# Order of the attention value products in an eight-core transformer kernel: two neighbouring key blocks taken together

## The chip, the cores and the metric

The kernel runs on one Trainium2 chip, on all 8 cores at once, with no exchange between them. Every core does the same amount of work on its own slice of the problem. The metric is the device time in microseconds (us) of the slowest core; lower is better.

## What is computed

The input `x` is 2 batches of 512 tokens with 128 features. Eight residual stages follow each other, each on a normed copy of `x`. Seven of them are of no concern here. The sixth stage is the one that the change touches. It is a four-layer causal transformer with 16 query heads, 4 key/value groups and 64 features to a head, and a mixture of 8 experts behind each attention:

```python
def _attention(x, wq, wk, wv, wo, cos, sin, causal_bias):
    ...
    q = q * c + _rot_half(q) * sn
    k = k * c + _rot_half(k) * sn
    ...
    scores = jnp.einsum('bhqd,bhkd->bhqk', q, k) / jnp.sqrt(jnp.asarray(HD, x.dtype))
    scores = scores + causal_bias
    attn = jax.nn.softmax(scores, axis=-1)
    out = jnp.einsum('bhqk,bhkd->bhqd', attn, v)
    out = out.transpose(0, 2, 1, 3).reshape(b, s, NH * HD)
    return out @ wo
...
for l in range(L):
    res = x
    h = _rms(x, ln1_w[l])
    h = _attention(h, wq[l], wk[l], wv[l], wo[l], cos, sin, causal_bias)
    x = jnp.clip(res + h, -100.0, 100.0)
    res = x
    h = _rms(x, ln2_w[l])
    h = _moe(h, wr[l], wg[l], wu[l], wd[l])
    x = jnp.clip(res + h, -100.0, 100.0)
```

## The kernel before

Four cores share a batch. In layers 0 to 2 each core computes all 512 tokens of its batch, as 4 tiles of 128 in two halves; in layer 3 it computes only the 128 tokens that it will write out.

**Sweeps and blocks.** Attention is cut into 52 sweeps (`SWEEPS`). A sweep is one group of 4 heads and one tile of 128 queries; it walks over the tiles of 128 keys that those queries may see. A pair (sweep, key tile) is a block; there are 136 blocks (`BLOCKS`, numbered through, and `FIRST_BLOCK[i]` is the first block of sweep i). In the first half of a layer the sweeps have 2 and 1 blocks by turns, in the second half 4 and 3 by turns. In layer 3 all four sweeps have 4.

**What a sweep does, step by step.**
- `rows(i, pair)`: TensorE computes scores with the queries on the partitions, for two heads at a time, into PSUM banks 0 and 1 (L1357, and L1367 or L1361 for the causal part). `max(i, pair)`: VectorE takes the row maxima from them (L2284). Where a sweep has 3 or 4 key tiles, both pairs use the same two banks, so `rows(i, 1)` has to wait until `max(i, 0)` has been read. `shift(i)`: GpSimd lays the maxima out beside the queries (L1026).
- `block(b)`: TensorE computes the scores of block b again, with the keys on the partitions and the shift added, into bank 2 or 3 by turns (`score_block`, L1385, L1387 or L1389, L1392). `probs(b)`: ScalarE takes the exponential into one of 4 buffers (L1761).
- `values(b)`: TensorE multiplies the probabilities with the values and a column of ones (`block_values`, L1417), into bank 5 or 6 by the sweep's number. The trace shows 16 small matmuls for each block, each with a weight load of its own.
- `normalise(i)`: VectorE divides by the sums when the last block's values are there (L2291, L2295). `turn(i)`: TensorE transposes the result (L1425). `out(i)`: ScalarE copies it away (L1767).
- In between, TensorE projects queries, keys and values of other groups (`project`, L1076 to L1078 and L1327). VectorE (L2256, L2257), GpSimd (L1013, L1014), ScalarE (L1752, L1753) and VectorE again (L2272) rotate them and split them in two parts.

**The order of the work.** Nothing is scheduled at run time. `transformer_steps()` gives every step a slot, a number in units of about one block, and sorts all steps by it. Each engine runs its own steps in exactly that order and waits on semaphores where a step needs another engine's result. `attend` gives out the slots of the sweeps. In it, `block(b)` stands 1.86 slots ahead of block b's own slot, `probs(b)` 1.79 ahead, and `values(b)` 0.2 behind. `values` is a step of TensorE alone, so no other engine's order depends on its slot.

Before the change TensorE's order is thus `block(b+2)`, `values(b)`, `block(b+3)`, `values(b+1)`, with rows, turns and projections between them. `FILL` adds a few dummy matmuls ahead of named steps, among them one ahead of `values(3)`.

Of the kernel before, what the change touches and what calls it, by code (L numbers as in the profile page):

```python
# [58 lines left out]
FIRST_BLOCK = [min(b for b, (i, _) in enumerate(BLOCKS) if i == s) for s in range(len(SWEEPS))] + [len(BLOCKS)]  # L59
# [59 lines left out]
def transformer_steps():  # L119
# [7 lines left out]
    def at(slot, part, *key):  # L127
        steps.append((slot, part, key))
# [27 lines left out]
    def attend(start, sweeps, ready):  # L156

        base = FIRST_BLOCK[sweeps[0]]
        for i in sweeps:
            first, last = start + FIRST_BLOCK[i] - base, start + FIRST_BLOCK[i + 1] - 1 - base  # L160
            for pair in range(2):
                slot = max(first - ROWS_LEAD, ready[SWEEPS[i][1]]) + 0.7 * pair
                at(slot, "rows", i, pair)
                at(slot + 0.3, "max", i, pair)
            at(slot + 0.66, "shift", i)
            at(last + 0.88, "normalise", i)
            at(last + 1.21, "turn", i)
            at(last + 1.62, "out", i)
            if SWEEPS[i][0] == LAST:
                at(last + 2.9, "own_wo", i)  # L170
                at(last + 1.63, "own_add", i)
            for b in range(FIRST_BLOCK[i], FIRST_BLOCK[i + 1]):
                at(start + b - base - LEAD + 0.06, "block", b)
                at(start + b - base - LEAD + 0.13, "probs", b)
                at(start + b - base + 0.2, "values", b)
        return start + FIRST_BLOCK[sweeps[-1] + 1] - base

    def route(slot, l, h):
# [12 lines left out]
    def experts(slot, l, h):  # L191

        for e in range(NE):
            at(slot + e, "up", l, h, e)
            at(slot + e + 0.33, "silu", l, h, e)
            at(slot + e + 1.08, "gate", l, h, e)
            at(slot + e + 1.7, "down", l, h, e)
            at(slot + e + 2.42, "weigh", l, h, e)
        at(slot + NE + 1.59, "add_moe", l, h)
        return slot + NE  # L200
# [152 lines left out]
    start = 0  # L353
# [9 lines left out]
    for l in range(LAST):  # L363
# [22 lines left out]
        start = attend(middle, sweeps[NG * TPH:], ready)  # L386
# [5 lines left out]
    start = experts(start + 7.09, LAST - 1, 1) + 2.56  # L392
# [8 lines left out]
    for g in range(NG):  # L401
        project_group(start + 2.35 + 1.76 * g, 2.65, LAST, g, 1)
        ready.append(project_group(start + 3.33 + 2.66 * g, 0.4, LAST, g, OWN_HALF) + 0.45)
    end = attend(start + 9.54, layer_sweeps(LAST), ready)
    normed(end + 2.84, LAST, 1, OWN_HALF)
    route(end + 12.49, LAST, OWN_HALF)
# [2225 lines left out]
```

## Time and profile before

| | us |
|---|---|
| median of 3 runs | 813.35 |
| lowest and highest run | 807.6 and 814.76 |
| profiled execution, its own device time | 806.42 |
| its span on the slowest core (core 7) | 804.6 |
| spans of the eight cores | 798.9 to 804.6 |
| TensorE matmuls busy | 676.8 (84% of the span) |
| TensorE weight loads busy | 549.8 (68%) |
| VectorE busy | 518.9 (64%) |
| ScalarE busy | 344.5 (43%) |
| GpSimd busy | 272.1 (34%) |

All rows are of core 7 in one profiled execution. PE stands for TensorE's matmuls, PEld for its weight loads, DVE for VectorE, ACT for ScalarE, POOL for GpSimd. Busy time of PE is the union of overlapping matmuls, whose ends are modelled, so a better measure of what a step costs TensorE is the time from its first start to the first start of the next step. The attention of the transformer lies between 232 and 262 us and between 303 and 405 us (layer 0's two halves and layer 1's first), 458 and 552 us, 605 and 661 us, and 720 and 750 us (layer 3).

### The profile page before, as it was taken

The page shows a single profiled execution, that of the slowest core. Times are in us where ns is not written, and L with a number is a line of the kernel's source. Part 1 is how long each engine was busy: PE and PEld are TensorE (multiplying, and loading weights), DVE is VectorE, ACT ScalarE, POOL GpSimd, SP SyncE. Part 2 cuts the span into 40 slices and gives each one's busy share as a digit, 9 for nine tenths or more (in the row PEclk, how much of TensorE's full clock was granted, in tenths as well). Part 3 has the DMA queues.
Part 4 walks back from the last instruction along what each step waited for, and adds up shares of the span by engine and source line. Part 5 has one row for each costly group of instructions (what it writes and reads, how often), then busy time and mean ns, then how long its engine had stood idle before and what let it go on. Part 6 is the DMA issues. An engine that isn't in the chain of part 4 may idle for free.

```text
span 804.6 us, 15962 instructions; the slowest of 8 cores (798.9 to 804.6 us)
## 1 busy us (share of the span) xinstructions
PE 676.8 (84%) x5857; PEld 549.8 (68%) x5857; DVE 518.9 (64%) x1432; ACT 344.5 (43%) x741; POOL 272.1 (34%) x387
## 2 busy tenths in 40 slices
PE   2978798368779789798999897999989898789778
PEld 2867575236757777566899675688977677556668
DVE  3544655866786596865769788675987644574353
ACT  2222165023535454644545566543555542244331
POOL 6223451221464054545402465450054420242000
PEclk9986998659969899899999999999999999799979
DMA  7200000002050000000022000001400002700130
GB/s 202 87 1 1 0 2 1 0 0 86 1 173 12 1 24 1 25 1 2 29 79 82 21 13 13 2 28 26 134 24 13 13 2 89 238 15 2 38 121 4
DMA packets 13285, 32.29 MB, mean 40 GB/s; under 512 B 2917, under 2 KB 6143, under 8 KB 13082
## 3 DMA queue, kind: packets, MB, share of 16 engines
q1 hardware_dynamic: 13210, 31.28, 12.6%
q8 instruction: 48, 0.79, 0.4%
q14 instruction: 27, 0.22, 0.1%
HBM read 31.21 MB, written 0.07 MB: 39 GB/s over the span
## 4 chain that ended last, share of the span: by engine, by line
PE 59%; DVE 17%; issue 12%; POOL 6%; ACT 5%; DMA 1%; SPq 0%; POOLq 0%; DVEq 0%; ACTq 0%
PE psum L1417 5%; PE psum L1484 4%; PE psum L1076 4%; PE psum L1078 4%; PE psum L1077 4%; PE psum L1510 3%; PE psum L1357 3%; DVE negmax L2284 3%; PE psum L1444 3%; DVE q_parts L2272 3%; PE psum L1055 3%; PE psum L1385 2%; PE psum L1392 2%; PE psum L1153 2%; POOL rot_cos L1014 2%
## 5 line engine op out<-in xcount | busy, mean ns | idle before, releaser
L1761 ACT ACTIVATE probs_block<-psum 128x512 f32<-128x512 f32 x136 | 80.7, 597 | 97.5 <-PE psum L1392 96.4
L1417 PEld LDWEIGHTS psum<-v_ones,probs_block 128*64 128x64 f32 x2176 | 76.9, 141 | 47.2 <-issue 42.6
L2284 DVE TENSOR_REDUCE negmax<-psum 128x2 f32<-128x1024 f32 (+3 forms) x104 | 87.8, 848 | 30.4 <-PE psum L1367 13.0
L1026 POOL TENSOR_TENSOR q_shift<-ident,negmax 64x256 fp32r<-64x256 f32 x104 | 66.7, 641 | 113.1 <-issue 65.8
L1417 PE MATMUL psum<-v_ones,probs_block 128*64 128x65 f32 x2176 | 95.5, 232 | 0.0
L1013 POOL TENSOR_TENSOR rot_sin<-rot_sin,rope 128x256 f32<-128x256 f32 x80 | 60.8, 760 | 84.3 <-DVE rot_sin L2257 83.1
L2272 DVE TENSOR_TENSOR q_parts<-rot_cos,q_parts 64x256 fp32r<-64x256 f32 (+1 forms) x112 | 61.4, 548 | 17.6 <-ACT q_parts L1753 15.9
L1357 PE MATMUL psum<-k_high,q_parts 128*128 128x512 f32 (+3 forms) x208 | 61.2, 378 | 13.6 <-DVE negmax L2284 7.6
L1014 POOL TENSOR_TENSOR rot_cos<-rot_cos,rot_sin 128x256 f32<-128x256 f32 (+1 forms) x88 | 65.0, 738 | 6.9
L1385 PE MATMUL psum<-q_parts,k_high 128*128 128x512 f32 x136 | 63.5, 467 | 3.4 <-DVE y L2328 2.6
L1392 PE MATMUL psum<-q_shift,k_low 128*128 128x512 f32 x136 | 59.5, 438 | 1.1 <-POOL q_shift L1026 1.1
L1752 ACT CAST q_shift<-rot_cos 64x256 fp32r<-64x256 f32 (+1 forms) x112 | 43.5, 389 | 39.4 <-POOL rot_cos L1014 38.2
L1076 PE MATMUL psum<-x_high,w_high 128*128 128x256 f32 x192 | 59.0, 307 | 0.3 <-issue 0.3
L1006 POOL TENSOR_TENSOR rstd<-var_eps,half_power 128x2 f32<-128x2 f32 (+1 forms) x15 | 10.3, 686 | 139.6 <-DVE var_eps L2138 139.6
L1077 PE MATMUL psum<-x_high,w_low 128*128 128x256 f32 x192 | 55.3, 288 | 0.0
L1078 PE MATMUL psum<-x_low,w_high 128*128 128x256 f32 x192 | 55.2, 287 | 0.0
L1865 ACT ACTIVATE sil<-psum 128x512 f32<-128x512 f32 x48 | 28.7, 597 | 59.2 <-PE psum L1078 59.0
L1484 PE MATMUL psum<-stream,hmo 128*128 128x128 f32 x384 | 51.8, 278 | 2.3 <-DVE hmo L2319 2.3
L1357 PEld LDWEIGHTS psum<-k_high,q_parts 128*128 128x128 f32 x208 | 34.9, 207 | 22.4 <-issue 14.9
L1484 PEld LDWEIGHTS psum<-stream,hmo 128*128 128x128 f32 x384 | 47.0, 192 | 3.3 <-DVE hmo L2319 3.2
L2319 DVE TENSOR_TENSOR hmo<-psum,sil 128x512 f32<-128x512 f32 x48 | 33.0, 686 | 22.3 <-ACT sil L1865 19.8
L2256 DVE TENSOR_TENSOR rot_cos<-psum,rope 128x256 f32<-128x256 f32 x80 | 33.6, 420 | 18.7 <-PE psum L1078 17.8
(385 smaller groups left out, 1619.3 us busy)
## 6 DMA issues: line engine op xcount, KB each, us to landing
stream<-in_expert_w SPq DMA_DIRECT2D x32, 384.0 KB, 3.5
stream<-in_expert_w SPq DMA_DIRECT2D x8, 768.0 KB, 7.5
aw<-in_attn_w SPq DMA_DIRECT2D x16, 224.0 KB, 2.6
wo_sb<-in_wo SPq DMA_DIRECT2D x4, 512.0 KB, 3.2
rope<-in_rope SPq DMA_DIRECT2D x1, 1024.0 KB, 4.8
nv_space<-in_nvw SPq DMA_DIRECT2D x1, 768.0 KB, 10.7
work<-in_l1wq SPq DMA_DIRECT2D x1, 512.0 KB
work<-in_l1wk SPq DMA_DIRECT2D x1, 512.0 KB
```

Of the source, the lines that this page charges most:

```text
L1014: pool.tensor_tensor(to_c, to_c, to_s, ALU.add).then_inc(rope_done, 1)
L1076: pe.matmul(to, w[0], x_high[:, cols], start=True, stop=False)
L1077: pe.matmul(to, w[1], x_high[:, cols], start=False, stop=False)
L1078: return pe.matmul(to, w[0], x_low[:, cols], start=False, stop=True)
L1357: pe.matmul(to, q_parts[:, g, 2 * pair + e, query_cols_in_half(l, qt)], k_high[:, g, 0:n], start=e == 0 or not pair_in_bank(i), stop=False)
L1385: pe.matmul(to, k_high[:, g, tok(kb)], q, start=True, stop=False)
L1392: pe.matmul(to, k_low[:, g, tok(kb)], q_shift[:, g, :, query_cols_in_half(l, qt)], start=False, stop=True).then_inc(block_full, 1)
L1417: mm = pe.matmul(bank[5 + i % 2][mine, h * VC:(h + 1) * VC], probs_block[:, b % PBUFS, tok(h)][:, mine], v_ones[:, g, kb, :], start=first ...
L1484: mm = pe.matmul(bank[output_bank(l, h, e, n)][:, tok(t)], hmo[:, n % 2, c * HS + t * P:c * HS + (t + 1) * P], stream[:, e, 2 * FF2 + c * ...
L1761: nc.scalar.activation(probs_block[:, b % PBUFS, :], bank[2 + b % SBUFS], ACT.Exp).then_inc(block_exp, 1)
L2272: ins = nc.vector.tensor_tensor(head[other], rotary(rot_c, slot, l, h, j)[mine], head[mine].bitcast(F32), ALU.subtract)
L2284: nc.vector.tensor_reduce(negmax[:, i % 3, 2 * pair:2 * pair + 2], scores, AX.X, ALU.max, negate=True).then_inc(max_done, 1)
```

## The change

The slot of `values(b)` grows by 0.99 for every block that has an odd number of blocks of its sweep still behind it, that is whose distance to the end of the sweep is even. It then stands at b + 1.19, just ahead of `values(b+1)` at b + 1.2. The last block of a sweep never moves. In a sweep of 4 blocks the first and the third are put off, in a sweep of 3 the second, in a sweep of 2 the first, in a sweep of 1 none.

```diff
@@ -172,7 +172,7 @@
             for b in range(FIRST_BLOCK[i], FIRST_BLOCK[i + 1]):
                 at(start + b - base - LEAD + 0.06, "block", b)
                 at(start + b - base - LEAD + 0.13, "probs", b)
-                at(start + b - base + 0.2, "values", b)
+                at(start + b - base + 0.2 + (0.99 if (FIRST_BLOCK[i + 1] - b) % 2 == 0 else 0), "values", b)
         return start + FIRST_BLOCK[sweeps[-1] + 1] - base
 
     def route(slot, l, h):
```

Nothing else differs. The instructions are the same in number and shape, and only TensorE's order changes: `block(b+2)`, `block(b+3)`, `values(b)`, `values(b+1)`.

## Rows read from the trace of the kernel before

**Rows 1.** Page of the profile: chain that ended last, by engine; and costliest groups, line L1417.

```profile
PE 59%; DVE 17%; issue 12%; POOL 6%; ACT 5%; DMA 1%; SPq 0%; POOLq 0%; DVEq 0%; ACTq 0%
...
L1417 PEld LDWEIGHTS psum<-v_ones,probs_block 128*64 128x64 f32 x2176 | 76.9, 141 | 47.2 <-issue 42.6
```

**Rows 2.** Timeline of PE, 655.5 to 660.5 us: start, us, instruction.

```profile
656.96 0.40 PE L1389 MATMUL psum<-causal_block,ident_r 128*128 128x512 f32 x1
657.20 0.39 PE L1392 MATMUL psum<-q_shift,k_low 128*128 128x512 f32 x1
657.51 0.69 PE L1417 MATMUL psum<-v_ones,probs_block 128*64 128x65 f32 x16
658.13 0.44 PE L1425 MATMUL psum<-ident,attn_out 128*128 128x128 f32 x2
658.50 1.15 PE L1417 MATMUL psum<-v_ones,probs_block 128*64 128x65 f32 x32
659.58 0.39 PE L1076 MATMUL psum<-x_high,aw_high 128*128 128x256 f32 x1
```

**Rows 3.** Timeline of PE: values of two blocks together, layer 3 and layer 1.

```profile
747.84 1.15 PE L1417 MATMUL psum<-v_ones,probs_block 128*64 128x65 f32 x32
...
401.83 1.31 PE L1417 MATMUL psum<-v_ones,probs_block 128*64 128x65 f32 x32
```

**Rows 4.** Timeline of PEld, 657 to 660.5 us.

```profile
657.51 0.55 PEld L1417 LDWEIGHTS psum<-v_ones,probs_block 128*64 128x64 f32 x16 [0.36 <-issue]
```

**Rows 5.** Waits of PE over the whole span: us in total, times, longest.

```profile
PE psum L1425 <- DVE attn_out L2295: 14.9, 17, 3.3
...
PE psum L1357 <- DVE negmax L2284: 7.6, 14, 1.1
PE psum L1076 <- DVE rot_sin L2257: 6.0, 3, 3.4
```

**Rows 6.** Timeline of all engines, 497.2 to 502.9 us: around values(68).

```profile
498.46 0.69 PE L1417 MATMUL psum<-v_ones,probs_block 128*64 128x65 f32 x16
498.55 1.21 DVE L2284 TENSOR_REDUCE negmax<-psum 128x2 f32<-128x1024 f32 x1
...
499.90 0.70 PE L1357 MATMUL psum<-k_high,q_parts 128*128 128x512 f32 x2 [0.75 <-DVE negmax L2284]
...
504.37 0.44 PE L1425 MATMUL psum<-ident,attn_out 128*128 128x128 f32 x2 [0.95 <-DVE attn_out L2295]
```

**Rows 7.** Timeline of PE: other waits directly behind a single block's values.

```profile
238.82 0.39 PE L1076 MATMUL psum<-x_high,aw_high 128*128 128x256 f32 x1 [3.37 <-DVE rot_sin L2257]
...
627.49 0.70 PE L1357 MATMUL psum<-k_high,q_parts 128*128 128x512 f32 x2 [0.84 <-DVE negmax L2284]
```

**Rows 8.** Timeline of PE: waits of turn behind four-block sweeps, and what follows.

```profile
335.45 0.69 PE L1425 MATMUL psum<-ident,attn_out 128*128 128x128 f32 x2 [2.95 <-DVE attn_out L2295]
...
336.92 1.14 PE L1417 MATMUL psum<-v_ones,probs_block 128*64 128x65 f32 x16
...
340.21 1.14 PE L1417 MATMUL psum<-v_ones,probs_block 128*64 128x65 f32 x16
...
354.10 0.44 PE L1425 MATMUL psum<-ident,attn_out 128*128 128x128 f32 x2 [1.73 <-DVE attn_out L2295]
```

**Rows 9.** Timeline of PE, 466 to 473 us: values(57) and values(58) at full clock.

```profile
469.62 0.69 PE L1417 MATMUL psum<-v_ones,probs_block 128*64 128x65 f32 x16
...
471.47 0.69 PE L1417 MATMUL psum<-v_ones,probs_block 128*64 128x65 f32 x16
```

**Rows 10.** Windows: stretch, us, busy us and count of PE, PEld, DVE, ACT, POOL; PEclk, DMA, GB/s.

```profile
355.50:359.00 3.50, 3.50 (x27) 2.69 (x24) 1.02 (x2) 0.73 (x2) 0.00 (x0) 0.51 0.00 0
...
492.00:513.00 21.00, 19.28 (x220) 14.86 (x218) 14.64 (x35) 11.02 (x24) 10.12 (x15) 1.00 0.01 2
513.00:560.00 47.00, 45.91 (x509) 37.43 (x508) 29.35 (x91) 22.87 (x50) 17.92 (x27) 1.00 0.04 13
```

**Rows 11.** Timeline of PE, 314 to 316 us: projections behind values(17).

```profile
314.68 0.39 PE L1076 MATMUL psum<-x_high,aw_high 128*128 128x256 f32 x1
```

## The prediction

> **What bounds the kernel now.** I read the chain that ended last first. TensorE holds 59% of it and VectorE 17% [rows 1], so in most stretches a microsecond of TensorE's time is a microsecond of the kernel. Then I read TensorE's waits. In attention it mostly waits for VectorE: 14.9 us at the turns, 7.6 us at the rows, 6.0 us at projections [rows 5]. Elsewhere it runs through, with 45.91 of 47 us busy in one such stretch [rows 10]. So the change acts where TensorE is the bound, and what it saves ahead of a turn that waits anyway is swallowed. The third view is the timeline. There the cost of a step is read from start to start.
>
> **What a block's values cost alone and in a pair.** Alone: the last score matmul (L1392) starts at 657.20, the values at 657.51 and the next step at 658.13 [rows 2]. That is 0.31 + 0.62 = 0.93 us from L1392 to the next step. Without values in between, a matmul of 512 columns is followed by the next after 0.24 us (656.96 to 657.20) [rows 2]. The block therefore costs 0.93 - 0.24 = 0.69 us where it stands alone. Behind another block's values: 32 matmuls last 1.15 us where 16 last 0.69 [rows 2], so the second block adds 0.46 us. The same 1.15 stands once more in layer 3 [rows 3]. The saving of a pair is 0.69 - 0.46 = 0.23 us. Of this, 0.07 is the slow entry (0.31 against 0.24) and 0.16 is the cost of leaving.
>
> The other end of this price: where the two blocks belong to different sweeps, 32 matmuls last 1.31 us [rows 3] and the second adds 0.62, which saves only 0.07. I take 0.23, because all new pairs lie within one sweep, as the two with 1.15 do. The 1.31 has another bank, and its second block has a turn's copy to wait for.
>
> The entry is slow because the weights come late: TensorE's loads stand idle for 0.36 us ahead of the values, and the first load starts with its matmul, at 657.51 [rows 4]. Over all blocks this idle time is 42.6 us [rows 1]. The Trainium skill, TensorE: Matmul & The Clock Gate, step-by-step part, has weight loads pulled ahead of running matmuls where row groups don't conflict or a background buffer is free. Were that so at this entry, a pair would save 0.16 instead of 0.23 and the sum below would be some 2 us smaller; the idle 0.36 us speaks against it here.
>
> **How many pairs.** Sweeps of 4 blocks hold 2 pairs, of 3 and 2 one. A layer of the first three has 4 + 12 = 16 pairs, layer 3 has 8: 56 in all. Two exist already, by an accident of the slots (658.50 and 747.84) [rows 2, 3], which leaves 54.
>
> **What else moves.** The values are TensorE's alone, so no other queue changes its order, and no DMA moves. On TensorE, `block(b+3)`, and often rows, a turn or projections, now pass `values(b)` and come up to 0.69 us earlier. A new wait for the probabilities isn't possible: `values(b)` now stands behind `block(b+3)`, which itself waits for `probs(b+1)`. ScalarE's `probs(b+4)` needs the buffer of block b, but it also waits for `block(b+4)`, which stands behind `values(b)`. The last block of a sweep, on which `normalise` waits, keeps its place; it comes earlier by what the pairs save. The dummy matmul ahead of `values(3)` moves with it, at no cost that I count.
>
> **Where the values were cover.** This is the price. VectorE takes the maxima of `rows(30, 0)` in 1.21 us, from 498.55; `values(68)`, from 498.46, runs meanwhile; then TensorE waits another 0.75 us until `rows(30, 1)` may start at 499.90 [rows 6]. With the change `values(68)` stands behind those rows and behind block 71. The rows still start when VectorE is done, the wait grows by 0.69, and the values come later, at 0.46 us. The pair costs 0.46 instead of saving 0.23. I went through all 54 this way, with the release of each step that passes. Nine are of this kind: `values` 0, 3, 14, 19, 28, 61, 68, 101, 108. The waits of 3.37 and 0.84 us belong to 0 and 101 [rows 7]. Five more (21, 43, 54, 83, 94) have rows behind them that started within 0.1 us of their release; they cost about 0.4 each. In the other 40 the steps that pass had 0.6 us or more in hand, turns among them.
>
> **What is swallowed.** After four-block sweeps in layers 0 to 2 the turn waits for VectorE, which is still busy with rotated queries: 2.95 and 1.73 us in two cases [rows 8], 0.95 in a third [rows 6]. Sixteen pairs lie right ahead of such a turn (sweeps 10, 12, 14, 24, 26, 28, 40, 42): 8 of the 40 and 8 of the 14. Neither their savings nor their costs reach the end. What remains:
> - 32 pairs that save: 32 x 0.23 = 7.4 us
> - 4 full losses of cover (0, 3, 14, 108): 4 x 0.46 = 1.8 us
> - 2 partial ones (43, 83): 2 x 0.4 = 0.8 us
> - projections that pass values at the head of VectorE's long stretches: the one at 314.68 now starts up to 0.62 us earlier [rows 11], and with it the rotation that ends in the wait of 2.95 us. The same can happen in three stretches; I take 0.3 us each beyond the pair's own 0.23, together 1 us.
>
> The sum is 7.4 - 1.8 - 0.8 + 1.0 = **5.8 us saved**. Against the profiled execution (806.42 us, span 804.6) that makes 800.6. That execution lies 6.9 us below the median, 813.35, and below the lowest run. The change is as large in either, so I put it against the median: 813.35 - 5.8 = **807.5 us**. The median of the new kernel's runs may itself fall anywhere in a band like that of before, 807.6 to 814.76.
>
> **Rivals.**
>
> *All of it arrives.* TensorE's savings ahead of a waiting turn are not lost if VectorE's queue is itself driven by rows and projections that now come earlier. For: the projections and rows that pass. Against: VectorE's own run of rotations. Then 54 x 0.23 = 12.4 us count in full, with the cover lost in 14 places made good: 801 us.
>
> *Lost cover also costs clock; slower.* After the waits of 2.95 and 1.73 us TensorE is at its lower level, 1.2 GHz: the granted clock is 0.51 from 355.5 to 359 [rows 10], and a block's values last 1.14 us instead of 0.69 [rows 8, 9]. From one block's values to the next it is 3.29 us (336.92 to 340.21) [rows 8] against 1.85 at 2.4 GHz (469.62 to 471.47) [rows 9], so a low stretch of 3.5 us costs 1.5. The waits of 0.75 and 0.84 us become 1.44 and 1.53, close to 1.73, and those at 14, 61 and 108 also grow by 0.69. If all five lead to a low stretch, that costs 7.5 us and the kernel is 1.7 us slower: 815 us. It decides from four such stretches on. Against it: waits of 0.95 and 0.75 us lie in a stretch at clock 1.00 [rows 6, 10]. The Trainium skill, Perfetto Trace Analysis, section Matmuls, asks that independent groups rotate through PSUM banks so that the emptying of one overlaps the next. Here both pairs of rows share two banks, the values were the overlap, and the trace agrees with its 0.75 us.
>
> *The pairs don't do it.* If the second block costs 0.62 as across sweeps, the savings are 32 x 0.07 = 2.2 us and the losses of cover 4 x 0.62 + 2 x 0.55 = 3.6 us, with 1 us for the projections: 813.7 us. Only the two pairs with 1.15 us speak against it.
>
> **How the numbers follow.** Chances: forecast 0.48, all of it 0.28, clock 0.14, no pairs 0.10. A measurement of this kernel can tell about 1%, or 8 us. The forecast with its own spread of 4 us either way falls below 805.2 us in about one case in five; the first rival nearly always does; the slow one reaches 821.5 only if two or three more stretches fall. That gives faster by over 1% 0.35, within 1% 0.57, slower 0.08. The range goes from the full saving, with runs like the lower ones of before (801 less 1.5), to the clock rival with a microsecond on top: 799.5 to 816.
>
> **What would show it.** Values of the same sweep in groups of 32 of about 1.15 us, 56 of them. PEld's idle time "issue" ahead of L1417 down from 42.6 us to some 23. PE's busy time at L1417 hardly lower. Waits of L1357 for the maxima up from 7.6 to about 13 us, in the places named. Waits of the turns for VectorE about as before or a little longer. Clock in 492 to 513 us still 1.00; if it has fallen, the clock rival is at work. Groups of 1.31 us would show the third rival. I am wrong if the turns' waits shrink much (then more arrives), or if the waits for probabilities, which I put at nothing, appear.

## The result, and the profile after

The change makes the kernel 1.1% faster. The median of six runs is 804.09 us (797.18 to 806.51), against 812.85 us for six runs of the kernel before beside them (807.6 to 814.76). The ratio is 0.9886 with a 95% interval of 0.9848 to 0.9924. The two medians differ by 8.8 us, the ratio makes it 9.3, and the prediction had 5.8. In a second comparison the ratio is 0.9869 (0.9848 to 0.9891). Sign and range held. As the rest shows, the sum does not hold term by term. Here and below a median is over all runs of a kernel, while a ratio leaves out runs in a slow state, in which the cores of a die run at a lower clock and the time is some per cent longer.

The page of the profiled execution, slowest core (core 1), has these lines for the values' weight loads and matmuls, to be set against [rows 1].

```profile
L1417 PEld LDWEIGHTS psum<-v_ones,probs_block 128*64 128x64 f32 x2176 | 72.9, 143 | 28.5 <-issue 22.6
...
L1417 PE MATMUL psum<-v_ones,probs_block 128*64 128x65 f32 x2176 | 83.7, 231 | 0.0
```

The idle time "issue" ahead of the values' loads fell from 42.6 to 22.6 us: about half of the entries into a block's values are gone. TensorE's waits, to be set against [rows 5], are those of core 7 of the kernel after, the core that all rows of before are from:

```profile
PE psum L1357 <- DVE negmax L2284: 15.8, 18, 2.0
...
PE psum L1425 <- DVE attn_out L2295: 12.2, 13, 2.9
```

The rows wait 8.2 us longer in all (7.6 before) and the turns 2.7 us less (14.9 before).

**The stages.** The time of the whole kernel varies by several microseconds from run to run, too much to find a place in it. I cut each core's attention into stages, from the first start of a stage's first score matmul (L1385) to the first start of its last block's values (L1417). The first halves of layers 1 and 2 overlap the stage ahead of them and are counted from its end. Both fences are of core 7. The columns are stretch, length, busy time and count of PE, PEld, DVE, ACT, POOL, then the granted clock, DMA share and GB/s. In order: first and second half of layer 0, first half of layer 1, second half, first half of layer 2 (left out in the first fence), second half, layer 3, and all that follows it. The kernel before:

```profile
230.16:260.14 29.98, 25.67 (x266) 19.30 (x266) 22.41 (x61) 15.34 (x34) 15.06 (x23) 0.90 0.37 124
299.96:375.88 75.92, 65.43 (x644) 49.07 (x644) 52.51 (x121) 39.88 (x89) 36.43 (x51) 0.89 0.03 7
375.88:402.46 26.58, 26.36 (x316) 21.60 (x315) 18.64 (x64) 13.45 (x31) 12.24 (x19) 1.00 0.07 22
453.33:523.25 69.92, 62.82 (x653) 46.33 (x653) 52.77 (x123) 41.74 (x92) 35.81 (x51) 0.95 0.03 8
...
600.67:659.01 58.34, 53.90 (x605) 39.53 (x607) 37.48 (x87) 32.01 (x67) 23.77 (x35) 0.97 0.04 10
713.33:748.36 35.03, 33.89 (x352) 21.34 (x352) 17.00 (x43) 16.09 (x38) 9.46 (x17) 1.00 0.01 1
748.36:804.58 56.22, 43.29 (x332) 40.05 (x328) 24.01 (x90) 14.70 (x31) 2.15 (x5) 0.88 0.18 58
```

The kernel after:

```profile
225.63:254.96 29.33, 24.48 (x266) 19.11 (x267) 22.38 (x61) 15.25 (x34) 15.06 (x23) 0.90 0.38 127
295.12:365.65 70.53, 59.58 (x645) 46.48 (x646) 51.99 (x121) 40.07 (x90) 35.96 (x51) 0.93 0.03 8
365.65:391.31 25.66, 25.11 (x320) 21.30 (x318) 18.16 (x64) 12.68 (x31) 12.48 (x19) 1.00 0.07 22
442.28:511.17 68.89, 59.63 (x654) 46.31 (x655) 51.88 (x123) 41.72 (x93) 35.65 (x52) 0.95 0.03 8
511.17:536.82 25.65, 25.10 (x321) 21.30 (x318) 18.16 (x64) 12.70 (x31) 12.48 (x19) 1.00 0.08 23
587.78:645.20 57.42, 49.16 (x605) 38.44 (x607) 37.17 (x87) 31.49 (x67) 23.80 (x35) 1.00 0.04 10
699.07:732.16 33.09, 31.98 (x353) 21.03 (x352) 17.02 (x43) 16.34 (x38) 9.47 (x17) 1.00 0.01 1
732.16:793.03 60.87, 48.47 (x332) 44.93 (x328) 24.18 (x90) 14.69 (x31) 2.15 (x5) 0.76 0.17 53
```

Two things are to be seen. More than half of the gain lies in one stage, layer 0's second half: 75.92 to 70.53 us. And in that stage the clock column moved too, from 0.89 to 0.93. The clock has two levels, 2.4 and 1.2 GHz. A mean of 0.89 over 75.92 us makes some 17 us at the lower one, a mean of 0.93 over 70.53 us some 10. Without rounding it is 16.9 and 10.2 us. But the low stretches were not simply fewer. Behind the turns of the middle of the stage they are gone, while the one at the stage's start grew from 3.4 to 6.8 us and one of 3.4 us came up 28.6 us into the stage.

The next table has the medians over the eight cores beside what the prediction's terms come to in each stage. Its own working gives those: pairs that save at 0.23, less the lost cover that it counted, plus 0.3 for one stretch of projections in each second half.

| stage | before | after | saved | forecast |
|---|---|---|---|---|
| layer 0, first half | 29.98 | 29.33 | 0.65 | -0.5 |
| layer 0, second half | 75.89 | 70.53 | **5.36** | 1.0 |
| layer 1, first half | 26.59 | 25.63 | 0.96 | 0.3 |
| layer 1, second half | 69.92 | 68.86 | 1.06 | 1.7 |
| layer 2, first half | 26.53 | 25.64 | 0.89 | 0.3 |
| layer 2, second half | 57.74 | 58.80 | -1.06 | 1.2 |
| layer 3 | 35.04 | 33.08 | 1.96 | 1.6 |

What follows layer 3 is 1 to 2 us longer in these two profiles. On some cores the granted clock reads 0.81 for tens of microseconds late in a run. I call this the late fall. On core 7 of the kernel after it adds some 3 us to what follows layer 3. On cores 0 and 1 it begins before layer 3, which then takes 37.0 us instead of 33.1, and what follows takes 61.6. For layer 3 and what follows it I used the cores without the late fall.

The late fall matters for the whole time. In the first profile of the kernel before no core has it, in its second four cores do. In the first profile of the kernel after, cores 6 and 7 have it behind layer 3 only, and cores 0 and 1, where it begins earlier, set the time: their spans are 802.6 and 802.8 us, those of the other six 788.8 to 795.6. The one of its six runs in which no core's mean clock is below 0.90 is the fastest, 797.18 us. So a few microseconds between two medians can be the share of runs with the late fall, and only the stages show what an order of the work is worth.

### The profile page after: what moved, and what is told of

Its sections match the earlier page's. It is cut to its first block, busy times and chain, and to the rows that moved or that the text cites. A ratio compares the mean times of both kernels' runs of the same rounds, so it can differ in the third digit from the quotient of the medians.

```text
span 802.8 us, 15962 instructions; the slowest of 8 cores (788.8 to 802.8 us)
## 1 busy us (share of the span) xinstructions
PE 671.3 (84%) x5857; PEld 556.9 (69%) x5857; DVE 515.9 (64%) x1432; ACT 342.2 (43%) x741; POOL 271.4 (34%) x387
## 4 chain that ended last, share of the span: by engine, by line
PE 61%; DVE 16%; issue 11%; POOL 6%; ACT 5%; DMA 0%; SPq 0%; POOLq 0%; DVEq 0%; ACTq 0%
PE psum L1417 6%; PE psum L1484 5%; PE psum L1076 4%; PE psum L1078 4%; PE psum L1077 4%; PE psum L1510 4%; PE psum L1357 3%; PE psum L1055 3%; PE psum L1444 3%; DVE negmax L2284 3%; DVE q_parts L2272 3%; PE psum L1385 2%; PE psum L1392 2%; PE psum L1153 2%; POOL rot_cos L1014 2%
## 5 line engine op out<-in xcount | busy, mean ns | idle before, releaser
L1761 ACT ACTIVATE probs_block<-psum 128x512 f32<-128x512 f32 x136 | 80.4, 598 | 97.1 <-PE psum L1392 95.5
L2284 DVE TENSOR_REDUCE negmax<-psum 128x2 f32<-128x1024 f32 (+3 forms) x104 | 87.6, 848 | 20.5 <-PE psum L1367 10.2
L1417 PEld LDWEIGHTS psum<-v_ones,probs_block 128*64 128x64 f32 x2176 | 72.9, 143 | 28.5 <-issue 22.6
L1417 PE MATMUL psum<-v_ones,probs_block 128*64 128x65 f32 x2176 | 83.7, 231 | 0.0
L1357 PE MATMUL psum<-k_high,q_parts 128*128 128x512 f32 (+3 forms) x208 | 58.6, 365 | 21.8 <-DVE negmax L2284 15.9
L1385 PE MATMUL psum<-q_parts,k_high 128*128 128x512 f32 x136 | 63.9, 470 | 4.2 <-DVE y L2328 2.6
L1014 POOL TENSOR_TENSOR rot_cos<-rot_cos,rot_sin 128x256 f32<-128x256 f32 (+1 forms) x88 | 64.6, 735 | 6.9
L1392 PE MATMUL psum<-q_shift,k_low 128*128 128x512 f32 x136 | 60.6, 446 | 1.1 <-POOL q_shift L1026 1.1
```

The costliest lines, as they stand in the source:

```text
L1014: pool.tensor_tensor(to_c, to_c, to_s, ALU.add).then_inc(rope_done, 1)
L1357: pe.matmul(to, q_parts[:, g, 2 * pair + e, query_cols_in_half(l, qt)], k_high[:, g, 0:n], start=e == 0 or not pair_in_bank(i), stop=False)
L1385: pe.matmul(to, k_high[:, g, tok(kb)], q, start=True, stop=False)
L1392: pe.matmul(to, k_low[:, g, tok(kb)], q_shift[:, g, :, query_cols_in_half(l, qt)], start=False, stop=True).then_inc(block_full, 1)
L1417: mm = pe.matmul(bank[5 + i % 2][mine, h * VC:(h + 1) * VC], probs_block[:, b % PBUFS, tok(h)][:, mine], v_ones[:, g, kb, :], start=first ...
L1761: nc.scalar.activation(probs_block[:, b % PBUFS, :], bank[2 + b % SBUFS], ACT.Exp).then_inc(block_exp, 1)
```

## The experiments

Each edit is to the line of the diff or to the table `FILL`. Times are medians; a ratio is against runs of the kernel before on the same chip.

**1. Passed, but not joined.** The first block's values fall behind rows, turns and projections, but stand just ahead of `block(b+3)`, so that score matmuls remain between the two blocks' values.

```diff
-at(start + b - base + 0.2, "values", b)
+at(start + b - base + 0.2 + (0.9 if (FIRST_BLOCK[i + 1] - b) % 2 == 0 else 0), "values", b)
```

> The values that the change puts off are put off by 0.90 slots instead of 0.99, so they pass the same rows, turns and projections but stop ahead of the next block's scores and do not touch the values of their neighbour (51 of the 56 pairs are not joined). Theory (joining saves 0.23 us a pair): the joined kernel's gain is missing; the stages lose 0.23 us for each pair against the changed kernel, 0.9 us in the first halves, about 2.5 in the second halves, 1.6 in layer 3, and the time is about that of before, 810 to 815 us. Rival (what helped is that rows, turns and projections come earlier, whatever the values do): within 3 us of the changed kernel, 802 to 807 us, and the 5 us of layer 0's second half are still there.

Measured: 818.3 us, ratio 1.0029 (1.0001 to 1.0057). Layer 3 is back at 35.04 us, the first halves of layers 1 and 2 at 26.73. So the saving in these stages belongs to the joining: 1.10 us for 4 pairs in a first half is 0.27 each, 1.96 us for the 7 new pairs of layer 3 is 0.28. The whole time is above the 810 to 815 us that I expected. The rows' waits were 17.9 us on the slowest core, so moving the values away costs cover with or without joining.

The second halves show both terms apart. Layer 2's takes 59.98 us, at clock 1.00 on seven of the eight cores. At the same clock the kernel before takes 57.72 and the kernel after 57.42. Passing alone thus costs 2.26 us there, of which 2.0 are the rows' waits (3.8 us before on core 5, 5.8 here on core 0), and joining brings back 2.56. In layer 1's second half joining is worth as much, 71.40 against 68.86 us, both at a clock of 0.95 on most cores. Layer 0's second half takes 74.05 us with 13.7 us at the lower clock, so 1.8 of the 5.36 us saved there come without any joining. Core 0 in layer 2's second half:

```profile
599.91:659.89 59.98, 52.71 (x606) 39.88 (x608) 37.23 (x87) 31.55 (x67) 23.83 (x35) 1.00 0.04 9
```

**2. Joined the other way.** The second block's values are brought forward to stand behind the first's, which stays where it was. Cover for the rows behind the first block stays, and the last block of a sweep comes early.

```diff
+at(start + b - base + 0.2 - (0.995 if (FIRST_BLOCK[i + 1] - b) % 2 == 1 and b > FIRST_BLOCK[i] else 0), "values", b)
```

> The same pairs are joined from the other side: the second block's values come forward by one block, directly behind the first's, and the first stays where it was (55 pairs). TensorE's saving for joining is the same; nothing is taken from in front of the rows that wait for maxima, but 0.46 us of values is added there. Theory (joining saves 0.23 us a pair, and cover lost at the rows cost part of it): the wait of the rows for the maxima is at or below the 7.6 us of before instead of 15.8, and the kernel is as fast as the changed one or up to 4 us faster, 799 to 805 us. Rival (the earlier rows and projections are the gain): slower than the changed kernel by 3 us or more, 807 to 813 us. A second rival is that the values now wait for their own probabilities; then waits of L1417 for L1761 of several us appear and the kernel is slower than before.

Measured: 817.83 us, ratio 1.0072 (1.0027 to 1.0117), slower, though the pairs are there. The waits on its slowest core (core 5):

```profile
PE psum L1425 <- DVE attn_out L2295: 20.6, 16, 4.1
PE psum L1357 <- DVE negmax L2284: 14.7, 19, 1.8
```

The rows wait nearly as long as in the kernel after, and the turns 8 us longer. The first half of layer 1 takes 28.00 us on core 7, 1.4 more than before. This refutes what I expected of it. Layer 0's second half, at 71.4 us (median), is 4.5 us shorter than before even so, at a clock of 0.96 on core 7. Where the joined pair stands decides as much as that it is joined. My reading is that the values brought forward push rows and projections back and feed VectorE late, while values put off let these through; no run separates this from other causes.

**3. Layer 0's second half alone.** Only blocks 12 to 39 are changed.

```diff
+at(start + b - base + 0.2 + (0.99 if (FIRST_BLOCK[i + 1] - b) % 2 == 0 and 12 <= b < 40 else 0), "values", b)
```

> Only the pairs of layer 0's second half (blocks 12 to 39) are joined, 12 of 56. Theory (the gain there, 5.35 us in the traces of before and after, is some 2 us of values and some 3 us of TensorE's clock, which is low for 10.2 instead of 16.9 us there): this stage alone gives 5 us again and the other stages are as before, 807 to 809 us. Rival (the clock of this stage differs from run to run and owes nothing to the order): the stage gives 1 to 3 us, 810 to 812 us.

Measured: 806.45 us, ratio 0.989 (0.9841 to 0.9938). That is as much as the change itself, from 12 of 54 pairs. The interval of 4 us either way leaves room for the 2 or 3 us that the other stages save. The stage itself became 5.69 us shorter (median over cores). Core 0:

```profile
297.71:367.88 70.17, 57.96 (x644) 45.57 (x646) 51.97 (x121) 40.04 (x90) 36.12 (x51) 0.95 0.03 8
```

One core of the kernel before (core 6) happened to have the same clock of 0.95 in this stage, and shows what the pairs do without it:

```profile
300.64:372.62 71.98, 61.61 (x644) 46.09 (x644) 52.12 (x121) 39.86 (x89) 36.31 (x51) 0.95 0.03 8
```

At equal mean clock the change saves 71.98 - 70.17 = 1.8 us here. The rest, up to the 75.89 us of the other cores, I put down to the clock. This is an estimate, as the low stretches of these two cores lie in different places of the stage.

**4. The clock alone.** The order of before, with 8, 4 and 4 dummy matmuls (bf16, 512 columns) in the waits ahead of the turns of sweeps 10, 12 and 14. Nothing is joined.

```diff
+("turn", 10): 8, ("turn", 12): 4, ("turn", 14): 4,
```

> The order of before, with 8, 4 and 4 dummy matmuls of 512 columns ahead of turns 10, 12 and 14, where TensorE waits 2.95, 1.73 and 1.75 us for VectorE and its clock is low afterwards. No values are joined. Theory (part of the gain in layer 0's second half is the clock): the low stretches behind these turns go away, the stage has 7 us of low clock or less instead of 16.9, and it is 3 to 4 us shorter than before without any joining: 808 to 810 us. Rival (the clock there is a consequence and costs nothing, because VectorE is the bound): the stage stays at 75.9 us, within 1 us.

Measured: 803.09 us, ratio 0.9846 (0.9819 to 0.9872), as much as the change itself. The wait of 2.95 us [rows 8] on core 7 now looks like this, in the timeline of PE:

```profile
330.30 0.69 PE L1417 MATMUL psum<-v_ones,probs_block 128*64 128x65 f32 x16
330.91 1.90 PE L1055 MATMUL psum<-ident_bf 128*128 128x512 bf16 x8
333.92 0.44 PE L1425 MATMUL psum<-ident,attn_out 128*128 128x128 f32 x2 [1.10 <-DVE attn_out L2295]
...
336.81 0.69 PE L1417 MATMUL psum<-v_ones,probs_block 128*64 128x65 f32 x16
```

The turn comes no earlier: 3.62 us behind the start of the values (330.30 to 333.92), and 3.63 before (331.82 to 335.45). But the work behind it runs at full speed. From the turn to the second block's values it is 2.89 us (333.92 to 336.81), and in [rows 8] 4.76 us (335.45 to 340.21). So 1.87 us come from 1.9 us of dummy work in a wait that was there anyway. The stage:

```profile
298.43:369.07 70.64, 63.77 (x661) 46.06 (x661) 52.31 (x121) 39.86 (x89) 36.07 (x50) 0.98 0.03 8
```

**5. Joined, with dummies too.** The change plus 4 dummy matmuls ahead of one projection, 4, 3 and 4 ahead of the same turns, and 8 ahead of the turn of sweep 26.

```diff
+("project", 0, 3, 1, 1): 4, ("turn", 10): 4, ("turn", 12): 3, ("turn", 14): 4, ("turn", 26): 8,
```

> The changed kernel with dummy matmuls of 512 columns in its five long waits: 4 ahead of the projection that waits 1.96 us, 4, 3 and 4 ahead of turns 10, 12 and 14, 8 ahead of turn 26. Theory (joining and the clock are two separate gains in layer 0's second half): the stage has 3.4 us of low clock or less and takes 68 to 69.5 us, shorter than joined alone (70.5) and than filled alone (70.65); layer 1's second half loses its 3.4 us of low clock and 0.5 to 1 us. 800 to 803 us. Rival (the stage is bound by VectorE once the clock is up, so joining adds nothing to the fill): it stays at 70.2 to 70.7 us.

Measured: 802.89 us, ratio 0.9871 (0.9796 to 0.9946): no better than without them, against expectation. On core 7 the stage takes 71.77 us at a clock of 0.93, where the kernel after needs 70.53 at the same mean clock. The dummies cost more than a microsecond there and didn't lift the clock. The low stretches say why there was nothing to win: on core 7 they lie 1.3 to 8.1 and 28.6 to 32.0 us into the stage, at the same places in both kernels. None of them stands behind the turns that were filled. On cores 3 and 5 at a clock of 0.98 the stage takes 70.6 us, and core 3 of the kernel after has 69.19 at that clock. Layer 1's second half takes 69.8 us at a clock of 0.98, against 68.9 at 0.95 without dummies. So a higher mean clock doesn't always mean a shorter stage.

**6 and 7. Some pairs left apart.** If lost cover is what rows pay for, leaving apart the pairs whose values covered them should win the price back. First all nine of second halves that have rows behind the first block:

```diff
+at(start + b - base + 0.2 + (0.99 if (FIRST_BLOCK[i + 1] - b) % 2 == 0 and b not in (14, 21, 28, 54, 61, 68, 94, 101, 108) else 0), "values", b)
```

> The changed kernel with nine of its pairs left apart: 14, 21, 28, 54, 61, 68, 94, 101, 108, the values behind which rows wait for maxima. The other 47 pairs stay joined. The prediction's theory (a pair that loses its cover costs 0.46 us instead of saving 0.23, unless a later wait swallows it): TensorE's wait for the maxima falls from 15.8 to about 8 us, layer 2's second half gets 0.7 us shorter, layer 0's 0.7, layer 1's nothing to 0.5: 802 to 803.5 us. Rival (rows that come earlier bring VectorE forward, so these pairs cost nothing or even save their 0.23): the second halves are as in the changed kernel or up to 1 us longer each, 804 to 807 us.

Measured: 807.75 us, ratio 0.9875 (0.9825 to 0.9925). On its slowest core (2) the rows' waits fell to 10.4 us (12.4 on core 7), and those of the turns rose to 16.0. Layer 1's second half takes 68.30 us at clock 1.00 on six cores and 68.8 at 0.95 on two, which is what the joined kernel has at 0.95; so its gain may be the clock alone. Layer 2's is 58.25 us against 58.80, both at 0.97. Layer 0's lost: 73.60 us on core 7, at a clock of 0.88:

```profile
296.95:370.55 73.60, 62.53 (x644) 49.17 (x646) 52.09 (x121) 40.20 (x90) 36.45 (x52) 0.88 0.03 8
```

So layer 0 was left joined in the next kernel, and only six were apart:

```diff
+... and b not in (54, 61, 68, 94, 101, 108) else 0), "values", b)
```

> The changed kernel with six pairs left apart, those of the second halves of layers 1 and 2 behind whose first values rows wait for maxima (54, 61, 68, 94, 101, 108). In the run with nine left apart those two halves took 68.3 and 58.2 us against 68.9 and 58.8 when joined, while layer 0's second half lost 3 us; here it keeps all its pairs. Theory (the price of cover is real where TensorE's clock is not touched): layer 0's second half 70.5 us, layer 1's 68.3, layer 2's 58.2, the whole about 1.1 us faster than the changed kernel, 802 to 804 us. Rival (the clock of each stage depends on when it begins, so the parts don't add up): one of the three stages is off by over 1 us.

Measured: 803.77 us, ratio 0.9803 (0.9777 to 0.9829). This is the lowest ratio here, below both intervals of the change itself, which begin at 0.9848; but those are other comparisons, and the interval of experiment 4 (0.9819 to 0.9872) overlaps it. How much of the difference is the order is not shown. The fastest run is 797.15 us, and that of the change 797.18. Of the three stages forecast, layer 1's second half is unchanged at 68.89 us where 68.3 was expected, and layer 2's takes 56.75 (median), 1.5 less than expected, as seven cores are at clock 1.00. So the parts did not add up as I had them. What the order gives for certain is 0.7 us in layer 2's second half. The two orders at `values(101)`, in the timeline of core 7, TensorE's rows alone. The kernel after, joined:

```profile
611.29 0.39 PE L1392 MATMUL psum<-q_shift,k_low 128*128 128x512 f32 x1
...
613.99 0.70 PE L1357 MATMUL psum<-k_high,q_parts 128*128 128x512 f32 x2 [1.96 <-DVE negmax L2284]
...
615.29 1.15 PE L1417 MATMUL psum<-v_ones,probs_block 128*64 128x65 f32 x32
616.84 0.39 PE L1385 MATMUL psum<-q_parts,k_high 128*128 128x512 f32 x1
```

Left apart:

```profile
613.52 0.40 PE L1392 MATMUL psum<-q_shift,k_low 128*128 128x512 f32 x1
...
613.85 0.69 PE L1417 MATMUL psum<-v_ones,probs_block 128*64 128x65 f32 x16
...
616.22 0.70 PE L1357 MATMUL psum<-k_high,q_parts 128*128 128x512 f32 x2 [1.13 <-DVE negmax L2284]
...
617.53 0.69 PE L1417 MATMUL psum<-v_ones,probs_block 128*64 128x65 f32 x16
618.61 0.40 PE L1385 MATMUL psum<-q_parts,k_high 128*128 128x512 f32 x1
```

From L1392 to the next block's first score matmul it is 5.55 us joined (611.29 to 616.84) and 5.09 apart (613.52 to 618.61): the 0.46 us of the prediction. The stage takes 56.71 us against 57.42, both at clock 1.00. The wait of 0.84 us that the kernel before has at this place [rows 7] is 1.96 joined and 1.13 apart. The Trainium skill, Perfetto Trace Analysis, section Matmuls, wants independent matmul groups to rotate through PSUM banks so that the emptying of one overlaps the next group. Here both pairs of rows share two banks, and these waits for the emptying agree with it.

**8. Six of the nine that the prediction counted as full losses.** Left apart are its four that count (0, 3, 14, 108), and 28 and 68, which it had as swallowed.

```diff
+... and b not in (0, 3, 14, 28, 68, 108) else 0), "values", b)
```

> The changed kernel with pairs 0, 3 (layer 0's first half), 14, 28 (its second half), 68 and 108 (one each in layers 1 and 2) left apart. The prediction priced each of 0, 3, 14 and 108 at 0.46 us joined and 0.23 us saved if it had no wait, and called 28 and 68 swallowed. So by it, left apart, the first half of layer 0 is 0.9 us shorter than joined (29.33), layer 2's second half 0.5 shorter (58.8), layer 1's unchanged (68.9). Rival (what passes the values starts VectorE earlier, so that the wait moves forward with it): the first half of layer 0 is longer than joined, up to 29.98 as before, and layer 2's second half unchanged or longer.

Measured in one run: 800.1 us. On core 7 the second half of layer 2 takes 56.94 us at clock 1.00, against 57.42: 0.48 for `values(108)`, as priced. Layer 1's second half is unchanged (68.9, both at a clock of 0.95), so `values(68)` is swallowed, as forecast. Layer 0's first half, however, takes 29.25 us against 29.33, where 0.9 was expected. In the timelines of PE on core 7, from the rows ahead of `values(0)` to `values(2)` and on to the turn of sweep 3, first joined (the kernel after), then apart:

```profile
228.72 0.33 PE L1357 MATMUL psum<-k_high,q_parts 128*128 128x128 f32 x2
...
239.83 0.69 PE L1417 MATMUL psum<-v_ones,probs_block 128*64 128x65 f32 x16
...
247.67 0.44 PE L1425 MATMUL psum<-ident,attn_out 128*128 128x128 f32 x2
```

```profile
227.71 0.33 PE L1357 MATMUL psum<-k_high,q_parts 128*128 128x128 f32 x2
...
238.32 0.69 PE L1417 MATMUL psum<-v_ones,probs_block 128*64 128x65 f32 x16
...
244.41 0.41 PE L1312 MATMUL psum<-ident,xn 128*128 128x128 f32 x2 [0.43 <-DVE xn L2144]
...
246.58 0.44 PE L1425 MATMUL psum<-ident,attn_out 128*128 128x128 f32 x2
```

The joined kernel needs 11.11 us for the first part, the other 10.61: `values(0)` costs 0.50, as priced. For the second part it is 7.84 against 8.26: joining `values(3)` saves 0.42 where 0.46 was charged. The wait of 0.43 us for `xn` is there only where the pair is apart. The sign of that place was wrong.

Layer 0's second half fell into three patterns over the cores of this one run: 68.6 us on four cores (clock 0.98), 73.6 on three, 71.6 on one.

**9. The price of a joint by itself.** The change plus one dummy matmul for each of four pairs: between the two blocks' values in layer 1's first half (and in the eight pairs of layer 3), ahead of the pair in layer 2's. The two first halves take the same time in the kernel after (25.66 and 25.65 us), so the difference is the price of breaking up a pair.

```diff
+("values", b): 1   # b = 41, 44, 47, 50 and 121, 123, ..., 135: between
+("values", b): 1   # b = 80, 83, 86, 89: ahead
```

> The changed kernel with one dummy matmul of 512 columns a pair: between the two blocks' values in the first half of layer 1 (4 pairs) and in layer 3 (8 pairs), but ahead of the pair in the first half of layer 2 (4 pairs). The two first halves are alike otherwise (25.63 us each). Theory (leaving and entering the values costs 0.23 to 0.28 us, which joining saves): ahead costs the matmul alone, 4 x 0.22 = 0.9 us, 26.5 us; between costs this and the joint, 4 x (0.22 + 0.25) = 1.9 us, 27.5 us; layer 3 goes from 33.08 to about 36.8 us. Rival (what is saved is the wait for semaphores ahead of each block's values or the passing of other steps, not the change of shape): both first halves take the same, 26.5 us, and layer 3 about 34.9.

Measured on core 4, first halves of layers 1 and 2, and layer 3:

```profile
365.13:392.68 27.55, 27.00 (x324) 22.03 (x322) 17.83 (x64) 12.79 (x31) 12.56 (x19) 1.00 0.07 21
513.33:539.90 26.57, 26.02 (x324) 21.66 (x322) 17.89 (x64) 12.72 (x31) 12.47 (x19) 1.00 0.06 22
702.08:738.40 36.32, 35.41 (x360) 22.32 (x358) 17.11 (x43) 16.46 (x38) 9.47 (x17) 1.00 0.01 1
```

A dummy ahead costs 0.92 / 4 = 0.23 us, one between 1.89 / 4 = 0.47. Breaking up a pair costs 0.24 us with every other step in its place. The prediction had 0.23 from two timeline rows. In layer 3 a dummy between costs 36.32 - 33.08 = 3.24 us, over 8 that is 0.40, where 0.46 was expected. In its timeline on core 4 a broken pair takes 1.56 us from its first values to the next step (710.39 to 711.95), and a joined one 1.08 in the kernel after (706.77 to 707.85). That is 0.48 again, so a part of it vanishes in waits of that stage. The kernel's own time, 813.87 us in the profiled run, is set by cores 6 and 7 with their late fall.

**10 and 11. Both kernels once more.** Unchanged copies.

> The changed kernel once more, for a second profile. If the clock in layer 0's second half follows from the order, its low stretches there are again some 10 us or less on most cores and the stage is 70.5 us; if it is chance, they differ from the first profile as much as from before.

> The kernel before once more, for a second profile. If the clock in layer 0's second half follows from the order, most cores again have 16.8 us of low clock there and the stage is 75.9 us; if it is chance, the stage is anywhere between 72 and 76.

Measured: 805.22 us (ratio 0.9869) and, in one run, 814.98. Layer 0's second half takes 70.53 and 75.88 us (medians over the cores), with the same 10.2 and 16.9 us at the lower clock as the first time. So in this stage the clock follows the order of the work on most cores: before, 14 of 16 cores have 16.8 or 16.9 us, and the other two 6.8 and 20.5; after, 15 of 16 have 10.2 (three of them at other places, at 71.8 us) and one has 3.4. In the other stages it is less fixed. Layer 2's second half had clock 1.00 on five cores in the first profile of the kernel before, and 0.97 on all eight in the second, at 58.22 us.

## Why the prediction was right in sign and range, and where its steps missed

**The price of a pair: right.** 0.23 us was forecast, 0.24 measured directly (experiment 9), 0.27 to 0.28 in whole stages (experiment 1). A saving of 0.07, as for a pair across sweeps, would have been the third rival; it is out. The Trainium skill, TensorE: Matmul & The Clock Gate, section Step-by-step: what each phase is for, has weight loads pulled ahead of running matmuls where the row groups don't conflict or the load goes to the background buffer. With that at the entry into the values a pair would have saved 0.16; the measured 0.24, with the idle loads of [rows 4], speaks against such a pull-ahead there. Which of its conditions is missing, no run shows.

**The number of pairs: right.** Core 7 has 53 runs of 32 small matmuls and 3 of 48 (a pair with another sweep's block behind it), so 56 pairs.

**The busy time of L1417: wrong.** I said that it would hardly fall; on the pages of the two kernels it fell from 95.5 to 83.7 us. The busy time of a group counts its ramp at both ends, and 16 matmuls alone (0.69) and 32 together (1.15) already showed that half the groups take 0.23 x 54 = 12.4 us less of it. I had the numbers and didn't apply them.

**The cover: the mechanism right, its size and reach not.** At `values(0)`, 101 and 108 it costs 0.46 to 0.50 us, as forecast (though I had 101 as swallowed). At `values(3)` the sign was wrong, and in the first halves of layers 1 and 2, where I charged 0.4 us each for 43 and 83, the four pairs save 0.96 and 0.89 us, which is all of 4 x 0.23. In layer 2's second half it is the other way round: I charged 0.46 us, and passing costs 2.26 (experiment 1). At the place of [rows 6], where I said the wait would grow by 0.69 us, it grew by 0.10. First core 7 before, then after, VectorE and TensorE:

```profile
497.66 0.96 DVE L2265 TENSOR_TENSOR k_low<-rot_cos,k_high 64x256 fp32r<-64x256 f32 x1
...
498.14 0.40 PE L1392 MATMUL psum<-q_shift,k_low 128*128 128x512 f32 x1
```

```profile
486.16 0.44 DVE L2265 TENSOR_TENSOR k_low<-rot_cos,k_high 64x256 fp32r<-64x256 f32 x1
...
486.53 1.21 DVE L2284 TENSOR_REDUCE negmax<-psum 128x2 f32<-128x1024 f32 x1
486.64 0.40 PE L1392 MATMUL psum<-q_shift,k_low 128*128 128x512 f32 x1
...
487.89 0.70 PE L1357 MATMUL psum<-k_high,q_parts 128*128 128x512 f32 x2 [0.85 <-DVE negmax L2284]
```

The maxima now start 0.11 us ahead of L1392. In the kernel before they started at 498.55 [rows 6], 0.41 us behind it (498.14). The step ahead of them on VectorE (`k_low`, L2265) starts 0.48 us ahead of L1392 in both kernels; it took 0.96 us before and takes 0.44 now. These 0.52 us are the difference: without them the wait would have grown by 0.62, nearly as forecast. The length repeats, 0.97 us on cores 0, 5 and 7 in the second profile of the kernel before. GpSimd is busy beside it in both kernels, but its L1014 starts just ahead of the long one (497.61 against 497.66) and 0.25 us behind the start of the short one (486.41 against 486.16). Whether that made the difference is not shown.

The step that failed is "the rows still start when VectorE is done": I moved TensorE's steps forward and took VectorE's time to be done as fixed. It moved, by half a microsecond here. In total the rows' waits grew to 15.8 us, not 13, and yet the sum came out better.

**What is swallowed: wrong for the most part.** `values(68)` is (experiment 8), and layer 1's second half saved 1.06 us for 12 pairs, less than the 1.7 forecast. But against the same order with the pairs not joined, joining is worth 2.5 us in each of the second halves of layers 1 and 2 (experiment 1), which is 0.21 to 0.23 us for every pair: nearly nothing of the savings ahead of waiting turns is lost. What eats them is the cover. In layer 2's second half, 2.56 of savings less 2.26 of cover leaves 0.3 us, where I had six pairs' savings and 0.3 us for projections, less one loss. That my terms came near the total is in part luck: savings and cover were both too small. The turns' waits shrank by 2.7 us, which I had named as the sign that more arrives.

**The mis-sized term: layer 0's second half.** Of the 3.5 us between 5.8 and 9.3, this stage explains more than all: 5.36 measured, 1.0 by my terms (1.6, were all three stretches of projections in it). At equal mean clock joining saves 1.8 us there (experiment 3), which my terms would bear. The other 3.6 us, by subtraction, go with the clock, which I had put at nothing: 16.9 us at the lower level became 10.2. I had seen the low stretches behind the waits of 2.95 and 1.73 us [rows 8, 10], but only asked whether the change would make more of them. The kernel after has the wait of 2.95 us down to 1.55, and no low stretch behind it. In the timeline of PE, then in a window of core 7:

```profile
331.54 0.44 PE L1425 MATMUL psum<-ident,attn_out 128*128 128x128 f32 x2 [1.55 <-DVE attn_out L2295]
...
333.61 1.15 PE L1417 MATMUL psum<-v_ones,probs_block 128*64 128x65 f32 x32
```

```profile
331.54:338.00 6.46, 5.93 (x59) 4.75 (x59) 5.94 (x15) 3.90 (x9) 1.29 (x3) 1.00 0.01 4
```

That the clock by itself can shorten the stage by so much is shown by experiment 4, which gets 5.24 us in this stage and a ratio of 0.9846 with no pair joined. The rival on the clock had the right mechanism with the wrong sign. Fewer or shorter waits alone don't decide it: experiment 6 has 45 of the 54 pairs joined, shorter rows' waits, and a clock of 0.88 there. Which of the moved waits brought the clock up stays open.

**Why the total is not larger.** Layer 2's second half lost 1.06 us instead of saving 1.2. At clock 1.00 it is 57.72 us before and 57.42 after, so 0.3 is saved there. Experiment 7 wins back 0.71 with 94, 101 and 108 apart, of which I had charged only the 0.46 of 108. On five of the eight cores after, the clock is 0.97 and the stage takes 58.80, another 1.4 us. The second profile of the kernel before has 0.97 on all eight cores as well, and 58.22 us, against 58.86 in the second of the kernel after. So the low stretch there is not new with the change, but with it the joined order is 0.6 us the slower one.

What follows layer 3 is a microsecond or more longer on cores without the late fall, at a clock of 0.82 (core 5) where before had 0.88 on core 7. No instruction of it was changed. In the second profiles both kernels have 0.85 there, at 56.5 us before and 56.8 to 57.3 after, so the larger part of this loss comes and goes with the run.

Core 5 of the kernel before in layer 2's second half, and then what follows layer 3 on core 5 of the kernel after:

```profile
597.66:655.38 57.72, 52.36 (x605) 38.59 (x607) 37.50 (x87) 32.01 (x67) 23.78 (x35) 1.00 0.04 10
```

```profile
734.67:792.79 58.12, 45.87 (x332) 42.16 (x328) 24.16 (x90) 14.69 (x31) 2.15 (x5) 0.82 0.17 56
```

## What to carry to other kernels

Price an edit to the order of the bottleneck engine twice: once with the other engines held still, once with their steps starting and lasting otherwise because the steps that feed them moved. Where low-clock stretches stand behind waits, treat them as part of the sum in both directions, and try a few dummy matmuls in those waits first: here they were worth as much as 54 joined pairs. Put them only where a low stretch follows, as elsewhere they cost time (experiment 5). Join only where the moved step isn't the cover of a wait: leaving three pairs apart gave 0.7 us in one stage. And test an order with the moves but without the joining: it shows two terms that cancel in the total.

## What the runs showed of the hardware that I had not expected

- **A wait of 2.95 us cut to 1.10 us by dummies kept the clock up:** 1.87 us gained in the 4.76 us behind it, and some 5 us in a stage of 76 us. The gain doesn't add to that of the joining (experiment 5).
- **The pattern of low stretches repeats in one stage:** 16.9 and 10.2 us in layer 0's second half, on most cores in two profiles of each kernel (experiments 10 and 11). Yet single cores can fall into another one (68.6, 71.6 and 73.6 us in one run of experiment 8), and in other stages the two profiles of one kernel differ.
- **Late in a run some cores are granted a clock of 0.81 for tens of microseconds:** layer 3 takes 37.0 us instead of 33.1 where it begins early enough, and such cores set the time of the kernel. In the profile of experiment 7 two cores had it from 279 us on already.
- **Leaving a run of 64-column matmuls for one matmul of 512 columns and coming back costs 0.24 us** beyond the matmul itself (experiment 9). The weight loads stand idle ahead of most such runs: 117 times before (42.6 us) and 63 times after (22.9 us) on core 7.
- **The same VectorE subtraction of 64 x 256 took 0.96 us in one order and 0.44 us in the other,** at the same place of the work. A reordering of TensorE changed it, though no instruction of either engine had changed.
